# The sequence stage reordered: expert ranks in bank 4 and places ahead of the attention sums, scores between the two state products, features early in the gate's argument

**Trace summary.** The page is one execution under the profiler, slowest core; times in us unless marked ns, Lnnn a source line. Parts: engine busy times, 40 slices in busy tenths (PEclk is TensorE's granted clock), DMA queues, the critical chain, the costliest instruction groups (busy, mean ns, idle before and its releaser), DMA issues. The chain is left out here.

```text
span 2182.8 us, 46586 instructions
## 1 busy us (share of the span) xinstructions
PE 1943.9 (89%) x15392; PEld 1667.0 (76%) x15392; DVE 1298.2 (59%) x4387; ACT 1147.0 (53%) x2638; POOL 800.7 (37%) x702
## 2 busy tenths in 40 slices
PE   3899589999989899998989999994799999999997
PEld 3896357767777777777777776773699999999997
DVE  4221548787787878778777878763344444444442
ACT  2553446565566556565666656541445445445452
POOL 4100113344443434343443434433144434444444
PEclk9999669999999999999999999996799999999999
DMA  9851300100101100010100010012678787787784
GB/s 240 177 122 38 80 8 21 32 28 24 32 27 30 29 28 27 27 30 26 33 27 28 28 31 28 24 32 66 169 188 187 176 193 184 177 195 179 181 194 90
DMA packets 211699, 187.41 MB, mean 86 GB/s; under 512 B 52532, under 2 KB 192792, under 8 KB 211544
## 3 DMA queue, kind: packets, MB, share of 16 engines
q1 hardware_dynamic: 179480, 157.11, 26.9%
q0 software_dynamic: 32112, 29.23, 8.9%
HBM read 140.31 MB, written 48.09 MB: 86 GB/s over the span
## 5 line engine op out<-in xcount | busy, mean ns | idle before, releaser
L1578 POOL DMA_INDIRECT out<-task_out,task_ids x159 | 268.3, 1687 | 388.5 <-DVE task_out L1511 326.7
L1131 POOL DMA_INDIRECT dispatched<-rows,dest x192 | 268.4, 1398 | 315.3 <-DVE rows L845 256.6
L1620 PE MATMUL psum<-task_w,task_hidden 128*128 128x192 f32 x1908 | 318.9, 326 | 0.5 <-DVE task_out L1509 0.5
L1620 PEld LDWEIGHTS psum<-task_w,task_hidden 128*128 128x128 f32 x1908 | 308.9, 190 | 0.8 <-issue 0.8
L1290 PE MATMUL psum<-back_t,w 96*128 96x273 f32 x1024 | 249.0, 396 | 0.0
L1290 PEld LDWEIGHTS psum<-back_t,w 96*128 96x128 f32 x1024 | 194.5, 191 | 49.2 <-issue 11.3
L1547 ACT ACTIVATE task_hidden<-psum,task_b 128x384 f32<-128x384 f32 x318 | 183.1, 580 | 80.9 <-PE psum L1609 79.7
L1537 ACT ACTIVATE task_w_hi<-task_w 128x768 fp32r<-128x768 f32 x106 | 83.8, 837 | 249.6 <-DMA task_b<-expert_b 249.6
L352 PE MATMUL psum<-w_class,pixels_t 128*128 128x192 f32 (+1 forms) x840 | 141.8, 335 | 11.9 <-DVE pixels_t L255 11.8
L742 DVE TENSOR_TENSOR scores<-psum,cst 91x546 f32<-91x546 f32 x192 | 129.6, 715 | 27.4 <-PE psum L1238 27.4
L1509 DVE TENSOR_TENSOR task_out<-psum,task_b 128x192 f32<-128x192 f32 x159 | 57.0, 358 | 146.8 <-PE psum L1620 146.8
(11 more groups left out here) (213 smaller groups left out, 4587.7 us busy)
## 6 DMA issues: line engine op xcount, KB each, us to landing
task_w<-in_ffn_w SPq DMA_DIRECT2D x53, 576.0 KB, 4.1
task_w<-in_ffn_w SPq DMA_DIRECT2D x53, 384.0 KB, 4.4
task_w<-in_ffn_w SPq DMA_DIRECT2D x106, 192.0 KB, 4.5
pixels<-in_x SPq DMA_DIRECT2D x28, 672.0 KB, 12.0
task_rows<-dispatched SPq DMA_DIRECT2D x53, 288.0 KB, 3.3
h<-tokens SPq DMA_DIRECT2D x34, 204.8 KB
h_again<-tokens SPq DMA_DIRECT2D x34, 204.8 KB
out<-h SPq DMA_DIRECT2D x32, 204.8 KB
```

Source lines behind the costliest of these rows:

```text
L1131: PO.indirect_dma_start(out=mem.xs, out_offset=bass.IndirectOffsetOnAxis(ap=di[:, t.lane, q, j:j + 1], axis=0), in_=row[:, t.lane, j, q, : ...
L1578: nc.gpsimd.indirect_dma_start(out=out, out_offset=bass.IndirectOffsetOnAxis(ap=ids[:, u % 4, q:q + 1], axis=0), in_=ys[:, p, q, :], in_of ...
L1620: last = MM(DOWN[q % 2][:, 0:D], hid[:, p, m, q * 128:(q + 1) * 128], w2[:, p, m, :], start=(m == 0), stop=(m == NM - 1))
```

**Timings so far.**

- time, median of 3 runs: 2187.82 us (2186.22 to 2189.41)
- the profiled execution: its own time: 2184.61 us
- span of its profile: 2182.8 us
- granted TensorE clock, mean of the span: 0.962
- busy: PE, DVE, ACT, POOL: 89%, 59%, 53%, 37% of the span

**Computes.**

```python
h = tok(x) ; h = concatenate([h, txt], axis=1)                 # 32 sequences of 273 tokens, 192 wide
h = h + attn(layernorm(h))
h = h + ffn(layernorm(h))                                      # top 2 of 8 experts

def attn(x):
    latent = silu(rmsnorm(x) @ w_comp)
    q, k, v = split(latent @ w_qkv)                            # 12 heads of 16
    q_f, k_f = [elu(rope(rmsnorm(a))) + 1 for a in (q, k)]     # the features
    params = latent @ w_reso
    gate = clip(1.2 * sigmoid(sem_amp * ctx_amp * cos(sem_phase - ctx_phase) * temperature) - 0.1, .05, .95)
    kv_states = cumsum(k_f v gate dt / df) * df                # along the sequence
    z_states  = cumsum(k_f dt / df) * df
    out = rmsnorm(q_f @ kv_states / max(q_f . z_states, 1e-5))
    x = x + out @ w_proj * silu(latent @ w_outgate)
    return x + (silu(rmsnorm(x) @ w1) * (rmsnorm(x) @ w2)) @ w3

def ffn(flat):
    top_w, top_i = top_k(softmax(flat @ router_w.T), 2)
    return sum over e of w_e * (gelu(flat @ w1[e] + b1[e]) @ w2[e] + b2[e])
```

**Patch.** Four things move in the sequence stage. The two rank products go to bank 4, right behind the transposes of x, and VectorE works out the places before the attention sums; TensorE's wait for the places' reads moves from the block FFN to ahead of the q and k products. The third transpose of the sums goes behind the latent product. The scores of chunk 0 come between the two state products on TensorE, and their masking ahead of the states' on VectorE. In the gate's argument VectorE does the third hidden product first, the features of chunk 0 in the first link and those of chunk 1 after the polynomial's fourth coefficient; ScalarE copies the transposed features of chunk 0 before the last SiLU and not behind the gate's tanh.

```diff
--- before.py
+++ after.py
@@ -632,20 +632,23 @@
 
                 def gate_argument(self, k):
                     self.wait(rest_a, NCH - 1, NCH)
+                    if k:
+                        k.hidden(2)
+                    features0 = lambda: self.features(0)
                     par = tg[:, :, 0:NPAR].rearrange("p c (h j) -> p c h j", j=4)
                     g = [gt[:, j, :] for j in range(6)]
                     g3 = lambda a: a.rearrange("p (c h) -> p c h", c=NCH)
                     self.link(V.tensor_tensor(g3(g[0]), par[:, :, :, 1], par[:, :, :, 3], ALU.subtract),
-                              V.tensor_scalar(g3(g[3]), par[:, :, :, 2], 1.0, None, ALU.add))
+                              V.tensor_scalar(g3(g[3]), par[:, :, :, 2], 1.0, None, ALU.add), meanwhile=features0)
                     self.link(V.tensor_tensor(g[1], g[0], g[0], ALU.mult),
                               V.scalar_tensor_tensor(g3(g[3]), par[:, :, :, 0], 1.0, g3(g[3]), ALU.add, ALU.mult))
                     self.link(V.tensor_scalar(g[2], g[1], COS_POLY[7], None, ALU.mult))
                     cosine = lambda p: V.scalar_tensor_tensor(g[2], g[2], COS_POLY[p], g[1], ALU.add, ALU.mult)
                     self.link(cosine(6))
-                    self.link(cosine(5), meanwhile=lambda: self.features(0))
-                    self.link(cosine(4), meanwhile=lambda: k and k.hidden(2))
+                    self.link(cosine(5))
+                    self.link(cosine(4), meanwhile=lambda: self.features(1))
                     self.link(cosine(3))
-                    self.link(cosine(2), meanwhile=lambda: self.features(1))
+                    self.link(cosine(2))
                     self.link(cosine(1))
                     V.scalar_tensor_tensor(g[2], g[2], COS_POLY[0], g[3], ALU.add, ALU.mult).then_inc(gate_arg, 1)
 
@@ -831,8 +834,8 @@
 
                 def places(self):
                     self.wait(rk_mm)
-                    before = bank[3][0:CH, 0:NCH * E].rearrange("p (c e) -> p c e", c=NCH)
-                    total = bank[3][0:CH, 32:32 + NCH * E].rearrange("p (c e) -> p c e", c=NCH)
+                    before = bank[4][0:CH, 0:NCH * E].rearrange("p (c e) -> p c e", c=NCH)
+                    total = bank[4][0:CH, 32:32 + NCH * E].rearrange("p (c e) -> p c e", c=NCH)
                     self.link(V.tensor_tensor(base[:, 1, :], base[:, 0, :], total[:, 0, :], ALU.add))
                     self.link(V.tensor_tensor(base[:, 2, :], base[:, 1, :], total[:, 1, :], ALU.add))
                     self.link(V.tensor_tensor(rk[:, :, :], before, base[:, :, :], ALU.add))
@@ -852,8 +855,8 @@
                 if t:
                     t.norm_in()
                 if a:
+                    a.scores(0)
                     a.state()
-                    a.scores(0)
                     a.scores(1)
                 if t:
                     t.norm_out()
@@ -867,13 +870,13 @@
             def period_end(f_, a_, b_, t_, after):
                 f, a = f_ and Front(f_), a_ and Attention(a_)
                 b, t = b_ and Back(b_), t_ and Tail(t_, Tail.TOP)
+                if t:
+                    t.places()
+                    t.end()
                 if a:
                     a.sums(0, 2, 0)
                     a.sums(2, 1, 6).then_inc(att_done, 1)
                     a.end()
-                if t:
-                    t.places()
-                    t.end()
                 if f:
                     f.head_norm(b)
                     f.gate_argument(b)
@@ -971,8 +974,8 @@
                         A(qb[:, q * NQK:(q + 1) * NQK], qc[:, q * NQK:(q + 1) * NQK], ACT.Exp)
                         A(qa[:, q * NQK:(q + 1) * NQK], qc[:, q * NQK:(q + 1) * NQK], ACT.Relu).then_inc(qk_exp, 1)
 
-                def qk_t(self):
-                    for q in range(NCH):
+                def qk_t(self, *chunks):
+                    for q in chunks:
                         self.wait(tq_mm, q, NCH)
                         src = mem.psum[:, QT[q]:QT[q] + 2, 0:GR * CH].rearrange("p k (g t) -> p k g t", g=GR)
                         A(qt[:, :, :, q * CH:(q + 1) * CH], src, ACT.Copy).then_inc(tq_a, 1)
@@ -1062,11 +1065,12 @@
                         b.silu(m)
                 if f:
                     f.features(0, 1, 2)
+                    f.qk_t(0)
                 if b:
                     b.silu(3)
                 if f:
                     f.gate()
-                    f.qk_t()
+                    f.qk_t(1, 2)
             periods(act, none, period)
 
 
@@ -1320,16 +1324,16 @@
                 def ranks(self):
                     self.wait(oh_done)
                     src = ohs[:, :, :].rearrange("p c e -> p (c e)")
-                    MM(bank[3][0:CH, 0:NCH * E], c("before", CH), src, start=True, stop=True)
-                    MM(bank[3][0:CH, 32:32 + NCH * E], c("ones", CH), src, start=True, stop=True).then_inc(rk_mm, 1)
+                    MM(bank[4][0:CH, 0:NCH * E], c("before", CH), src, start=True, stop=True)
+                    MM(bank[4][0:CH, 32:32 + NCH * E], c("ones", CH), src, start=True, stop=True).then_inc(rk_mm, 1)
 
             def period(f_, a_, b_, t_, after):
                 f, a = f_ and Front(f_), a_ and Attention(a_)
                 b, t = b_ and Back(b_), t_ and Tail(t_)
                 if a:
                     a.state(0)
+                    a.scores(0)
                     a.state(1)
-                    a.scores(0)
                 if b:
                     if t:
                         t.wait(h2_done)
@@ -1361,16 +1365,17 @@
                     if b:
                         b.wait(x2_a)
                     f.x_t()
+                if t:
+                    t.ranks()
                 if a:
                     a.sums_t(1)
+                if f:
+                    f.latent()
+                if a:
                     a.sums_t(2)
                 if f:
-                    f.latent()
-                if t:
-                    if b and not f:
-                        b.wait(x2_a)
-                    t.ranks()
-                if f:
+                    if t:
+                        t.wait(rk_read)
                     f.qk()
                     if a:
                         a.wait(att_done)
@@ -1378,6 +1383,8 @@
                 if b:
                     if f:
                         f.wait(qk_sq, 2, NCH)
+                    elif t:
+                        t.wait(rk_read)
                     b.up(0)
                     if f:
                         f.wait(rest_a, 1, NCH)
@@ -1387,8 +1394,6 @@
                     if f:
                         f.wait(rest_a, 2, NCH)
                     b.up(2)
-                    if t:
-                        t.wait(rk_read)
                     b.down(0)
                     b.up(3)
                     b.down(1)
```

**Estimate beforehand.** TensorE was taken to set the pace of the sequence stage, at 38.0 us a period. Gains of 0.5 and 0.25 us sum to 0.75 us a period, over about 29 periods 22 us, so 2166 us, range 2153 to 2178.

**After the run.** Run time went down by 0.51%.

The changed kernel takes 2177.39 us (median, 2172.2 to 2177.9) against 2187.82 us before; the ratio is 0.9949 with a 95% interval of 0.9933 to 0.9966. The profiled execution has a span of 2175.9 us. The gain is 10.4 us, half of the 22 us that the sum gave; the time lies inside the range of 2153 to 2178 us by 0.6 us.

What follows compares the result with a forecast made beforehand.

Steps and rivals of the forecast that it cites:

- Scores between the states: Start of a period: chunk 0's scores masked 0.57 us sooner, shortening TensorE's 0.48 and 0.23 us waits; 0.5 us a period won.
- Features early: End of a period: most of a 0.89 us wait and the 0.93 us copy wait removed; 0.25 us counted of 1.8.
- Ranks and places within slack: Sequence stage: ranks and places move within slack, and the sums still end before the gate products need them; counted as nothing.
- the forecast sum: Sequence stage: all gains together, 0.75 us a period, over about 29 periods 22 us.
- The way to the other side: Period's end: delayed SiLU pushes gate's weights past the next states, gain lost plus 0.3 us, near 2197 us; slower: 0.08.

**Why the prediction was right in sign and range, and half the gain was missing.**

The main cause of the measured 10.4 us: the new order of the scores and of the features gains about 22.7 us, and the new place of the ranks and places gives about 12.6 us of it back. With the ranks and places put back alone the changed kernel took 2164.84 us; with only them changed, the kernel before took 2203.55 us in place of 2187.57. The forecast counted them as nothing. Its range, 2153 to 2178 us, held by 0.6 us, and no term of it allowed for this loss: that the time still fell inside is luck.

- **Scores between the states, forecast 0.5 us a period: right.** From the states to the projection TensorE took 4.69 us in place of 5.20 to 5.24 in every period. Done alone, this took the kernel from 2187.57 to 2172.29 us, 15.3 us, where 0.5 us in 29 periods is 14.5.
- **Features early, two waits of 1.8 us a period attacked and 0.25 us counted: right in size, too simple in the waits.** TensorE's wait for the features at the first transposes fell from 0.89 to 0.21 us, and the 0.93 us wait for ScalarE's copy went. But VectorE's features of the other two chunks are now waited for (0.25 and 0.57 us). The copy of the transposed features, now ahead of the 1.28 us table load, pushes the last SiLU back, as forecast, and the third down product waits for the hidden product made from it (0.18 us). So 1.2 of the 1.8 us of waits stand there still. The end of a period gained 0.25 us net in one kind of period (0.67 less 0.42). In the other it gained 0.32, but not from the features alone: with the ranks and places left as before, the features gave 0.25 us in the one kind (37.40 to 37.15 us) and 0.11 in the other (37.43 to 37.32). The Trainium skill, ScalarE: Activation LUTs, section Table sets, says that cheap functions such as copy are in every table set; the trace agrees, since moving the copy ahead of the load neither added a load (71 before and after) nor changed its 1.28 us.
- **Ranks and places within slack, counted as nothing: this step failed.** It was read from one period, in which VectorE reaches the places (each row's place within its expert) in time. VectorE's loop holds two periods, and where it jumps back, between the choice of the top experts and the second half of the period, VectorE stands idle for 3.7 to 4.3 us, in 13 of the 28 periods. Before the change the attention sums stood behind that gap: in one such period they ended at 742.48, and the rest products (the latent's columns other than q and k), which need them, began at 742.77, so there were only 0.29 us of slack to spend. The change puts the places' reads and arithmetic, 1.4 us (in the changed kernel from 736.58 to the sums at 737.94), between the gap and the sums, and has q and k wait for the places besides. TensorE loses 1.00 us from the latent to the FFN in each such period, about the 1.4 us less the slack. The sums alone would hold the rest products that long: they end at 739.75 and the rest products start at 739.81, whenever q and k start; no run has the two waits apart. These periods ended 0.18 us longer than before, while the others became 0.75 us shorter, just the forecast sum (0.55 at the start and 0.25 at the end, less 0.06 between). 15 times 0.75 less 13 times 0.18 is 8.9 us. In the two traces these 28 periods differ by 9.1 us and the whole spans by 6.9 (2182.8 and 2175.9), so the difference between these figures and the 10.4 us of the medians lies outside of the periods that the change touches; single times of the changed kernel differ by more (2172.2 to 2177.9 us).
- **That the gap is the loop's own** follows from VectorE's loop with four periods in its body, and nothing else changed: the gap came 6 times in place of 13, and the changed kernel went from 2177.39 to 2169.14 us, where 7 periods at 0.95 us are 6.6. What VectorE waits for in the gap no run tests, but the traces have a sign of it, told in the last section.
- **The way to the other side did not happen.** It was that the delayed SiLU pushes the gate's weights and the weighted values past the start of the next states, for a time near 2197 us. The gate's weights did come late (GpSimd's weighting of the values started at 792.70 and took 1.17 us, with the next states at 794.08), but they ended in time, and no wait of TensorE names them.

**What to carry to other kernels.**

A software pipeline with a loop body of two periods can have two kinds of period, and slack must be read in the one with the loop's edge; here one line of the waits, 13 times 4 us on VectorE ended by no releaser, told where. Where the trace shows such a gap at a loop's jump, nothing that another engine is close to needing should stand right behind it: put there what is needed late, or make the body longer, which with four periods in place of two took 8.2 us off the changed kernel. To close the loop where the engine has slack should serve as well, but was not run. Of several waits attacked at the end of a period, count only what the last chain that meets there leaves, and look for the waits that stand behind them: of 1.8 us of waits 1.2 us stood there after the change, most of it on other products, and the period gained 0.25.
